# Edge records written 128 rows at a time, and their writes shared out over more stages

## The chip, the cores and the metric

The kernel runs on one core of a Trainium2 chip. The metric is the device time of one execution in microseconds (us). All engines of the core work side by side: TensorE (PE), VectorE (DVE), ScalarE (ACT), GpSimd (POOL) and SyncE (SP). GpSimd issues all indirect DMAs, those that take the row addresses from a column of indices.

## The reference

A graph with 3,125 nodes of 64 features and 103,125 edges sorted by destination goes through four layers, each of the form `x = x + layer(relu(layernorm(x)))`:

```
x = x + gatv2_twice(h, src, dst)                 # 4 heads of 64, then 1 head
x = x + relation_attention(h, src, dst, type)    # softmax over the edges of a node
x = x + gcn_twice(h, edge_weight, src, dst)
x = x + pair_layer(h, src, dst, edge_attr_8)     # the last layer
# pair_layer:
p1 = tanh(p @ pp_W + pp_b)
hid = concat(p1[idx_i], p1[idx_j]) @ pi_W1 + pi_b1
i1 = einsum('ecb,eb->ec', (hid @ pi_W2).reshape(-1, 64, 8), basis)
out = p.at[idx_i].add(tanh(i1 @ ii_W + ii_b))    # idx_i = src, sums over source nodes
```

## The kernel before

The edges come sorted by destination, but the last layer sums over sources. So an early stage, `edge_slots`, finds for every edge its slot in an order by source: 98 windows (`GWINS`) of 32 source nodes, each with room for 9 x 128 edges (`GE` = 1152). For every edge a record of 10 words (`EDGE`: destination, source within its window, 8 basis values) has to be written to row `slot` of the DRAM table `edge_rows`. Only the last stage, `slot_pairs`, reads that table; it waits for all writes first (`wait_put`).

The records lie on chip as `edge_rec`, 125 partitions (`ET`) x 825 tiles (`TILES`) x 10 words, and the slots as `slot`, 125 x 825. One indirect DMA on GpSimd writes one tile, 125 records to 125 scattered rows. That is `put_edges(pool, most)` (L213 to L219): it issues the next `most` tiles of `put_order`. The 825 writes aren't made in one place but spread over the stages between `edge_slots` and `slot_pairs`, each behind or between GpSimd's other work of the stage. The number of each call is written out by hand.

The program is a sequence of stages. Each is a `Stage` that holds a block with one program per engine and ends in a barrier of all engines. The stages in order, with the writes that each issues now:

- `edge_slots` (L3028): VectorE and TensorE rank the edges of 275 sets of 3 tiles in 5 batches of 55 sets. As soon as a batch has its slots (`slotted`), GpSimd issues 50 writes, after each of the first four batches: 200. Ahead of them a DMA clears the table (`cleared`), and VectorE and ScalarE lay out the records (`laid`).
- `dense_records` (L1694): 25 writes, then 20 indirect gathers of the edge lines (L1753), which wait for ten stores of SyncE (`lined`).
- `edge_windows` (L2233): two gathers of 98 rows (L2254).
- `dense_build` (L1816): 125 steps. In each VectorE makes three products or comparisons (L1859, L1866, L1869), GpSimd one product (L1883), followed by one or two writes in turn, and TensorE 20 matmuls (L1900) from them.
- `normalise` (L496), before each layer's tables: mainly VectorE, nothing on GpSimd.
- `node_tables` (L552) for the first attention layer: TensorE, ScalarE and VectorE make rows, SyncE stores them (L635) and waits for their landing, GpSimd makes 85 writes.
- `heads_pass`: 882 gathers of 128 rows (L2361) and the attention arithmetic. Then `finish_heads`, the second `node_tables` with 45 writes, `thirds_pass` with 882 gathers (L2661), `finish_thirds`, `normalise`.
- `dense_softmax` (L1931): 25 steps. In each VectorE finds a maximum and a `diag` of shifts (L2085), TensorE spreads it, VectorE applies it (L2090), ScalarE raises it (L2055), GpSimd multiplies (L1984) and then makes 5 writes.
- `normalise`, `dense_gcn` (L2131): 50 loads of 1.5 MB by SyncE and their matmuls; 130 writes on GpSimd, which has no other work there. `normalise` again.
- `slot_tables` (L3207): `slot_p1` with 10 writes, then node tables with all that are left, 17 now.
- `slot_pairs`: 882 gathers (L3363), the last layer's arithmetic.

## Time and profile before

| | |
|---|---|
| median of 3 runs | 5683.84 us (5679.61 to 5686.3) |
| profiled execution | 5689.51 us, its span 5687.7 us |
| POOL busy | 4052.0 us, 71% of the span |
| PE busy | 4306.7 us, 76% |
| DVE busy | 3070.5 us, 54% |
| mean granted TensorE clock | 0.81 |

The profile records one execution. Its times are us from the span's start unless marked ns. In a group, "idle before" is the time its engine stood still just ahead of its instructions, with what ended the wait; "issue" is time in which the profile shows nothing that was waited for. A name with q, such as POOLq, is the engine's own instruction queue; a wait for PEq, POOLq or DVEq at the start of a stage is a wait at the barrier. `DMA_INDIRECT` on POOL is the time that GpSimd takes to issue one indirect DMA, not the transfer.

### The profile page before, as it was taken

The page shows a single profiled execution, that of the slowest core. Times are in us where ns is not written, and L with a number is a line of the kernel's source. Part 1 is how long each engine was busy: PE and PEld are TensorE (multiplying, and loading weights), DVE is VectorE, ACT ScalarE, POOL GpSimd, SP SyncE. Part 2 cuts the span into 40 slices and gives each one's busy share as a digit, 9 for nine tenths or more (in the row PEclk, how much of TensorE's full clock was granted, in tenths as well). Part 3 has the DMA queues.
Part 4 walks back from the last instruction along what each step waited for, and adds up shares of the span by engine and source line. Part 5 has one row for each costly group of instructions (what it writes and reads, how often), then busy time and mean ns, then how long its engine had stood idle before and what let it go on. Part 6 is the DMA issues. An engine that isn't in the chain of part 4 may idle for free. (4 is left out here: it accounts for less than half of the span.)

```text
span 5687.7 us, 102374 instructions
## 1 busy us (share of the span) xinstructions
PE 4306.7 (76%) x38854; PEld 2883.3 (51%) x38854; DVE 3070.5 (54%) x6010; ACT 1797.7 (32%) x4764; POOL 4052.0 (71%) x3669
## 2 busy tenths in 40 slices
PE   1940899954888888846777777748867599999997
PEld 1940788842555555532222222236656366666665
DVE  4940899933666666622222222269911277777775
ACT  0000444432444444421111111112200255555553
POOL 0587799967777777757777777638865477777774
PEclk9975899967999999975555555558888599999998
DMA  2201244334555555532222232223377222222222
GB/s 71 34 5 33 100 143 155 138 89 112 136 139 138 138 138 137 137 54 53 53 60 58 53 65 53 51 74 115 104 272 300 47 59 60 69 59 65 64 60 58
DMA packets 339734, 532.45 MB, mean 94 GB/s; under 512 B 208656, under 2 KB 239438, under 8 KB 323096
## 3 DMA queue, kind: packets, MB, share of 16 engines
q1 hardware_dynamic: 209353, 312.02, 17.1%
q0 software_dynamic: 128512, 213.37, 16.5%
q8 instruction: 308, 5.05, 0.4%
q14 instruction: 175, 1.43, 0.1%
q10 hardware_dynamic: 1386, 0.58, 0.0%
HBM read 413.06 MB, written 112.00 MB: 92 GB/s over the span
## 5 line engine op out<-in xcount | busy, mean ns | idle before, releaser
L216 POOL DMA_INDIRECT edge_rows<-edge_rec,slot x825 | 1013.9, 1229 | 359.4 <-issue 302.3
L3363 POOL DMA_INDIRECT slot_far<-far_rows,slot_rec x882 | 851.6, 966 | 326.6 <-issue 268.0
L2661 POOL DMA_INDIRECT one_src_rows<-one_rows,win_src x882 | 859.9, 975 | 275.6 <-issue 268.6
L2361 POOL DMA_INDIRECT head_src_rows<-head_rows,win_src x882 | 839.8, 952 | 272.1 <-issue 256.7
L3547 DVE TENSOR_TENSOR slot_z<-slot_ps_rep,slot_hid 128x384 f32<-128x384 f32 x1176 | 573.2, 549 | 301.3 <-PE slot_ps_rep L3406 301.3
L1900 PE MATMUL dense_ps_made<-dense_cell,dense_row 128*128 128x250 f32 x2500 | 548.5, 378 | 24.5 <-POOL dense_cell L1883 15.2
L2381 PE MATMUL head_ps_m<-ident,head_src_rows 128*128 128x128 f32 x1764 | 356.3, 288 | 227.8 <-DMA head_src_rows<-head_rows,win_src 225.4
L1900 PEld LDWEIGHTS dense_ps_made<-dense_cell,dense_row 128*128 128x128 f32 x2500 | 469.1, 190 | 103.8 <-ACT dense_full L1914 36.0
L2512 DVE TENSOR_TENSOR head_pos<-head_ps_m,head_small 128x384 f32<-128x384 f32 x588 | 300.3, 552 | 362.9 <-ACT head_small L2460 344.0
L3416 PE MATMUL slot_ps_y<-slot_z,w_z 128*64 128x192 f32 x4704 | 448.5, 333 | 0.7 <-ACT slot_i L3486 0.7
L2680 PE MATMUL one_ps_m<-ident,one_src_rows 128*128 128x128 f32 x294 | 139.9, 476 | 363.9 <-DMA one_src_rows<-one_rows,win_src 363.9
L2381 PEld LDWEIGHTS head_ps_m<-ident,head_src_rows 128*128 128x128 f32 x1764 | 253.1, 144 | 301.3 <-DMA head_src_rows<-head_rows,win_src 273.5
L2783 DVE TENSOR_TENSOR one_pos<-one_ps_m,one_small 128x384 f32<-128x384 f32 x98 | 54.6, 558 | 639.8 <-ACT one_small L2748 639.8
L2460 ACT ACTIVATE head_small<-head_ps_m 128x384 f32<-128x384 f32 x588 | 254.5, 484 | 406.4 <-PE head_ps_m L2383 406.1
L3416 PEld LDWEIGHTS slot_ps_y<-slot_z,w_z 128*64 128x64 f32 x4704 | 312.1, 137 | 85.7 <-issue 51.8
L2383 PE MATMUL head_ps_m<-head_spread,head_xr 96*128 96x128 bf16 x1764 | 325.3, 223 | 0.0
L1883 POOL TENSOR_TENSOR dense_cell<-dense_same,dense_weight 128x1250 f32<-128x1250 f32 x125 | 285.1, 2281 | 21.2 <-DVE dense_same L1859 18.0
L2022 PE MATMUL soft_ps_flat<-soft_share,soft_aug 125*65 125x125 f32 x1250 | 291.3, 405 | 2.5 <-POOL soft_share L1984 2.5
L1912 ACT COPY dense_full<-dense_ps_made 128x125 f32<-128x125 f32 x625 | 173.9, 278 | 320.9 <-PE dense_ps_made L1900 320.8
L2680 PEld LDWEIGHTS one_ps_m<-ident,one_src_rows 128*128 128x128 f32 x294 | 53.8, 183 | 414.6 <-DMA one_src_rows<-one_rows,win_src 391.4
L2394 PE MATMUL head_ps_e<-head_pos,att_wide 128*64 128x384 f32 x1176 | 258.3, 518 | 0.1
L2747 ACT ACTIVATE one_small<-one_ps_m 128x384 f32<-128x384 f32 x98 | 48.1, 491 | 634.5 <-PE one_ps_m L2686 634.5
(357 smaller groups left out, 9356.8 us busy)
## 6 DMA issues: line engine op xcount, KB each, us to landing
gcn_share<-dense_ew SPq DMA_DIRECT2D x50, 1562.5 KB, 16.1
dense_ew<-dense_full SPq DMA_DIRECT2D x25, 1562.5 KB, 5.6
dense_rel<-dense_full SPq DMA_DIRECT2D x25, 1562.5 KB, 9.6
soft_share<-dense_rel SPq DMA_DIRECT2D x25, 1562.5 KB, 7.0
head_rel_b<-win_rel SPq DMA_DIRECT2D x98, 288.0 KB
one_rel_b<-win_rel SPq DMA_DIRECT2D x98, 288.0 KB, 3.5
head_src_rows<-head_rows,win_src POOLq DMA_INDIRECT x882
one_src_rows<-one_rows,win_src POOLq DMA_INDIRECT x882
```

The lines of the kernel that those rows point to most:

```text
L216: pool.indirect_dma_start(self.edge_rows, bass.IndirectOffsetOnAxis(ap=self.slot[:, t:t + 1], axis=0), self.edge_rec[:, t, :], None, bound ...
L1883: pool.tensor_tensor(cell[n % SLOTS][:, :, :, 1, :], same[:, n % 2, :, :, :], weight[:, c % 2, :, g * WN:(g + 1) * WN].unsqueeze(3).to_bro ...
L1900: mm = pe.matmul(made[w], row[r][:, half, w, :], cell[r][:, half, w, :, :], start=(half == 0), stop=(half == 1))
L2022: mm = pe.matmul(flat_ps[c % 2], aug[:, t, :], share[0:ET, c % RINGS, :, t], start=(t == 0), stop=(t == NT - 1))
L2361: pool.indirect_dma_start(src_rows[:, s, t, :], None, rows, bass.IndirectOffsetOnAxis(ap=core.win_src[:, w, t:t + 1], axis=0)).then_inc(ro ...
L2381: pe.matmul(to, src_rows[:, r, t, 1 + c * (P + 1):(c + 1) * (P + 1)], core.ident[:, :], start=True, stop=False, is_transpose=True)
L2383: mm = pe.matmul(to, xr[:, s, c * P:(c + 1) * P], spread[0:96, s, t * P:(t + 1) * P], start=False, stop=True)
L2512: last = v.tensor_tensor(pos[:, k % 2, c, :], m_ps[k % 2][c], small[:, k % 2, c, :], ALU.max)
L2661: pool.indirect_dma_start(src_rows[:, s, t, :], None, core.one_rows[t % GROUPS % 2], bass.IndirectOffsetOnAxis(ap=core.win_src[:, w, t:t + ...
L3363: pool.indirect_dma_start(far[:, s, t, :], None, core.far_rows, bass.IndirectOffsetOnAxis(ap=rec[:, w % RECS, t, 0:1], axis=0)).then_inc(r ...
L3416: mm = pe.matmul(y_ps[a_ * D:(a_ + 1) * D, :], core.w_z[:, c, :], z[:, k % 2, c, a_ * HALF:(a_ + 1) * HALF], start=(c == 0), stop=(c == 3))
L3547: v.tensor_tensor(z[:, k % 2, r, :], rep[r], hid[:, k % 2, :], ALU.mult).then_inc(z_set, 1)
```

## The change

Three things are changed.

1. `slot` and `edge_rec` get 128 partitions. Each tile gets three spare rows, partitions 125 to 127, with zero records and slots of their own behind the table, which is longer by 32 rows a tile (`SPARE`). `put_edges` therefore writes 128 rows with each DMA.
2. VectorE sets these spare rows at the start of `edge_slots`: it clears partitions 96 to 127 of `edge_rec`, and makes the spare slots with seven rows of up to 128 and one of 825. Its own write of the records' second word and ScalarE's copies wait for that (`spare_set`), since partitions 96 to 124 are written again with the true values.
3. The numbers of writes change. `edge_slots` 50 to 35 for a batch (200 to 140), `dense_records` 25 to 15, first tables 85 to 75, second tables 45 to 35, `dense_gcn` 130 to 135. New ones: `edge_windows` 9, `normalise` 8, 12, 8 and 12 in its four places, `finish_heads` 8, `finish_thirds` 8. The last tables take what is left, 37 in place of 17. The total is 825 as before.

```diff
+SPARE = P - 96
...
-        self.slot = sb("slot", [ET, TILES], I32)
-        self.edge_rec = sb("edge_rec", [ET, TILES, EDGE], I32)
+        self.slot = sb("slot", [P, TILES], I32)
+        self.edge_rec = sb("edge_rec", [P, TILES, EDGE], I32)
...
-        self.edge_rows = dram("edge_rows", [GWINS * GE, EDGE], I32)
+        self.edge_rows = dram("edge_rows", [GWINS * GE + SPARE * TILES, EDGE], I32)
...
-                                    self.edge_rec[:, t, :], None, bounds_check=GWINS * GE - 1, oob_is_err=True
+                                    self.edge_rec[:, t, :], None, bounds_check=GWINS * GE + SPARE * TILES - 1, oob_is_err=True
...
-def normalise(core, tag, h_t):
+def normalise(core, tag, h_t, puts=0):
...
+            @block.gpsimd
+            def _(pool):
+                core.put_edges(pool, puts)
...
-                core.put_edges(pool, 25)
+                core.put_edges(pool, 15)
...
-                core.put_edges(pool, 130)
+                core.put_edges(pool, 135)
...
+                core.put_edges(pool, 9)
...
+                core.put_edges(pool, 8)
...
-        normalise(core, "norm1_win", h_t)
+        normalise(core, "norm1_win", h_t, 8)
...
-                    lambda pool: core.put_edges(pool, 85))
+                    lambda pool: core.put_edges(pool, 75))
...
-                    lambda pool: core.put_edges(pool, 45))
+                    lambda pool: core.put_edges(pool, 35))
...
-        normalise(core, f"norm3_{win}", h_t)
+        normalise(core, f"norm3_{win}", h_t, 12 if dense else 0)
...
-    normalise(core, f"norm4_{win}", None)
+    normalise(core, f"norm4_{win}", None, 8 if dense else 0)
...
-        normalise(core, f"norm5_{win}", h_t)
+        normalise(core, f"norm5_{win}", h_t, 12 if dense else 0)
...
-                        core.put_edges(pool, 50)
+                        core.put_edges(pool, 35)
...
                 act.wait_ge(raw_in, 32)
-                act.copy(core.edge_rec[:, :, 0:1], dst_t[:, :].unsqueeze(2)).then_inc(laid, 1)
+                act.wait_ge(spare_set, 2)
+                act.copy(core.edge_rec[0:ET, :, 0:1], dst_t[:, :].unsqueeze(2)).then_inc(laid, 1)
...
+                v.memset(core.edge_rec[96:P, :, :], 0).then_inc(spare_set, 1)
+                for n in range(0, TILES, P):
+                    v.tensor_scalar(spare[96:P, n:min(n + P, TILES)], core.iota_row[96:P, 0:min(P, TILES - n)], float(SPARE),
+                                    float(GWINS * GE - 96 + SPARE * n), ALU.mult, ALU.add).then_inc(spared, 1)
+                v.wait_ge(spared, -(-TILES // P))
+                v.tensor_scalar(core.slot[96:P, :], spare[96:P, :], core.iota_col[96:P, 0:1], None, ALU.add
+                                ).then_inc(spare_set, 1)
                 v.wait_ge(src_in, 16)
...
                 v.wait_ge(step, 2)
+                v.wait_ge(spare_set, 2)
...
-                            last = v.tensor_scalar(core.slot[:, ts], rank[:, ts], float(GWINS * GE - 1), None, ALU.min)
+                            last = v.tensor_scalar(core.slot[0:ET, ts], rank[:, ts], float(GWINS * GE - 1), None, ALU.min)
```

The `put_edges(pool, 9)` stands at the end of `edge_windows`' GpSimd program, the `put_edges(pool, 8)` in a new one of `finish_heads` and the same of `finish_thirds`.

## Rows read from the trace of the kernel before

**Rows 1.** The page's groups: line, engine, op | busy, mean ns | idle before.

```profile
L216 POOL DMA_INDIRECT edge_rows<-edge_rec,slot x825 | 1013.9, 1229 | 359.4 <-issue 302.3
...
L2361 POOL DMA_INDIRECT head_src_rows<-head_rows,win_src x882 | 839.8, 952 | 272.1 <-issue 256.7
...
L1900 PE MATMUL dense_ps_made<-dense_cell,dense_row 128*128 128x250 f32 x2500 | 548.5, 378 | 24.5 <-POOL dense_cell L1883 15.2
...
L1883 POOL TENSOR_TENSOR dense_cell<-dense_same,dense_weight 128x1250 f32<-128x1250 f32 x125 | 285.1, 2281 | 21.2 <-DVE dense_same L1859 18.0
```

**Rows 2.** Timeline of `edge_slots`: start us, duration us, engine, line.

```profile
123.12 0.17 POOL L3090 MEMSET slots_blank<- 128x90 f32 x1 [41.60 <-POOLq L110]
...
128.69 0.59 DVE L3153 TENSOR_SCALAR slots_at<-slots_src_t 125x825 f32<-125x825 int32 x1 [13.00 <-DMA slots_src_t<-in_src_t]
...
177.92 0.06 DVE L3191 MEMSET slots_most<- 1x1 f32 x1
...
179.07 1.53 POOL L216 DMA_INDIRECT edge_rows<-edge_rec,slot  x1 [55.60 <-issue]
...
350.43 0.06 DVE L3191 MEMSET slots_most<- 1x1 f32 x1
...
482.10 1.22 POOL L216 DMA_INDIRECT edge_rows<-edge_rec,slot  x1 [0.31 <-issue]
487.82 1.16 POOL L1745 MEMSET rec_pad<- 1x1280 int32 x1 [4.50 <-POOLq L3617]
```

**Rows 3.** Timeline of GpSimd: a gather of 125 rows, one of 98.

```profile
558.33 1.21 POOL L1753 DMA_INDIRECT rec_wide<-rel_line,win_at  x1 [0.30 <-issue]
...
581.79 0.96 POOL L2254 DMA_INDIRECT edges_srcs<-src_line,win_at  x1 [0.30 <-issue]
```

**Rows 4.** Timeline of VectorE: a memset of 128 x 1152 words.

```profile
4511.66 1.02 DVE L3555 MEMSET slot_split<- 128x1152 uint32 x1 [0.19 <-issue]
```

**Rows 5.** Timeline of `dense_records`: the last store, the first gather.

```profile
496.77 4.17 SPq L1741 DMA_DIRECT2D rel_line<-rec_nat  x1
...
529.43 1.25 POOL L1753 DMA_INDIRECT rec_ends<-src_line,win_at  x1 [0.31 <-issue]
```

**Rows 6.** DMA busy tenths in 40 slices of 482 to 600 us.

```profile
DMA  0044455200000101133333333330000000712000
```

**Rows 7.** Windows, `dense_build`: us, PE, PEld, DVE, ACT, POOL busy, PEclk, DMA.

```profile
595.00:1177.00 582.00, 548.48 (x2500) 469.06 (x2500) 550.15 (x425) 268.08 (x1250) 518.26 (x313) 0.99 0.39 140
```

**Rows 8.** Timeline of TensorE inside `dense_build`.

```profile
704.84 8.70 PE L1900 MATMUL dense_ps_made<-dense_cell,dense_row 128*128 128x250 f32 x40 [0.33 <-POOL dense_cell L1883]
```

**Rows 9.** SyncE's waits in the first node tables: us, times, longest.

```profile
SPq L571 <- PEq L571: 19.3, 1, 19.3
...
SPq L571 <- DMA gat_win<-tab_win_part: 13.4, 1, 13.4
```

**Rows 10.** SyncE's longest wait in the second node tables.

```profile
SPq L571 <- DMA gat_win<-tab_win_part: 7.5, 1, 7.5
```

**Rows 11.** Timeline of `dense_softmax`: one product, the `diag` beside it.

```profile
3862.83 5.72 POOL L1984 TENSOR_TENSOR soft_share<-soft_share,soft_term 125x3125 f32<-125x3125 f32 x1 [0.31 <-ACT soft_term L2055]
...
3867.26 1.36 DVE L2085 TENSOR_SCALAR soft_diag<-ident,soft_shift 125x125 f32<-125x125 f32 x1
```

**Rows 12.** DMA queues during `dense_gcn`: packets, MB, share of 16 engines.

```profile
q1 hardware_dynamic: 7200, 80.00, 91.2%
q0 software_dynamic: 4160, 0.80, 2.7%
```

**Rows 13.** Timeline: `norm4`, the start of `dense_gcn`, the last tables' start.

```profile
4151.92 1.82 DVE L512 TENSOR_REDUCE norm_mean<-x 125x25 f32<-125x1600 f32 x1 [1.65 <-PEq L110]
...
4163.99 0.18 DVE L2209 TENSOR_SCALAR gcn_half<-has_edges 125x25 f32<-125x25 f32 x1 [0.75 <-PEq L110]
4164.80 1.21 POOL L216 DMA_INDIRECT edge_rows<-edge_rec,slot  x1 [20.83 <-issue]
...
4428.82 0.42 POOL L621 MEMSET slot_uv_part<- 125x384 bf16 x1 [2.62 <-POOLq L110]
```

More of the change, by code:

```diff
@@ L2830, in finish_heads, with _ @@
         with nc.Block() as block:
+            @block.gpsimd
+            def _(pool):
+                core.put_edges(pool, 8)
             @block.tensor
@@ L2865, in finish_thirds, with _ @@
         with nc.Block() as block:
+            @block.gpsimd
+            def _(pool):
+                core.put_edges(pool, 8)
             @block.scalar
@@ L3058, in edge_slots @@
         blank = st.sb("blank", [P, GTILES, EDGE])
+        spare = st.sb("spare", [P, TILES])
         at = st.sb("at", [ET, TILES])
@@ L3070, in edge_slots @@
         run = [st.bank(f"run{i}")[0:ET, 0:COLS] for i in range(2)]
-        src_in, raw_in, blank_set, cleared, step, hot_set, counted, ranked, moved, slotted, laid = (
-            st.sem(n) for n in ("src_in", "raw_in", "blank_set", "cleared", "step", "hot_set", "counted", "ranked",
+        spare_set, spared, src_in, raw_in, blank_set, cleared, step, hot_set, counted, ranked, moved, slotted, laid = (
+            st.sem(n) for n in ("spare_set", "spared", "src_in", "raw_in", "blank_set", "cleared", "step", "hot_set", "counted", "ranked",
                                 "moved", "slotted", "laid"))
-        edge_f = core.edge_rec[:, :, :].bitcast(F32)
+        edge_f = core.edge_rec[0:ET, :, :].bitcast(F32)
         with nc.Block() as block:
```

## The prediction, made before the changed kernel was run

> **What bounds the kernel now.** I began with the page's groups: the write of edge records (L216, `put_edges`) is GpSimd's costliest group, 825 instructions of 1229 ns, against 952 ns for each of the 882 gathers of the heads pass [rows 1]. I then read GpSimd's timeline to see where the 825 stand and, stage by stage, which engine finishes last, since every `Stage` ends in a barrier. What the reader should see is that one line has different worth in different stages. I counted 200 writes in `edge_slots`, 25 in `dense_records`, 188 in `dense_build`, 85 in the first node tables, 45 in the second, 125 in `dense_softmax`, 130 in `dense_gcn`, 10 in `slot_p1` and 17 in the last tables.
>
> In `edge_slots` VectorE is through just after 350 us, but the last write starts at 482.10 and the next stage at 487.82 [rows 2]: some 130 us belong to GpSimd alone. Inside the attention passes GpSimd issues one gather behind the other; nothing of the change touches them.
>
> **The price of a write.** A write of 125 rows starts every 1.52 us (1.22 and a gap of 0.30). Gathers of other row counts bound the new price: one of 125 rows takes 1.21 us, one of 98 rows 0.96 [rows 3], one of 128 rows 0.95 [rows 1]. So 125 is the dear one, and not for its length; direction hardly counts either, since the 125-row gather costs what the 125-row write costs. I take 0.97 + 0.30 = 1.27 us for a write of 128 rows. The lower bound is the heads gather's 0.952 + 0.30 = 1.25. The upper one is a price by rows, 1.52 x 128/125 = 1.56. No row shows a 128-row write, hence both stay.
>
> The Trainium skill (DMA: Bandwidth & Descriptors, the section on why a DMA increments its semaphore by 16) says that the generator takes the largest number of engines up to 16 that divides the outer dimension: 5 for 125, 14 for 98, 16 for 128. That orders the three rows as they are, and by it the sum would be the one below.
>
> **Stage by stage.**
> - `edge_slots`, VectorE. It now clears 32 partitions x 8250 words, makes seven rows of up to 128 and one of 825 before its first step at 128.69. The nearest memset does 1152 words in 1.02 us [rows 4], so about 7.3 us; with 7 x 0.2 and 0.6, some 9 us from about 123.2 (GpSimd's first work there is at 123.12) to 132.2, of which the wait for `src_t` covers all but 3.5. Bounds: 0 (twice the memset rate) and 9. ScalarE's copies wait for a load that lands later, and hide it.
> - `edge_slots`, GpSimd. First write at 179.07 + 3.5 = 182.6; batches come 43.3 us apart ((350.43 - 177.92)/4), 35 writes need 44.5, so it issues without a break: 182.6 + 1.8 + 139 x 1.27 = 360.9, less the gap of 0.3. VectorE ends near 355, so GpSimd still ends last by a little. With the same 4.5 us to the next stage it starts at 365.1 instead of 487.8: **-122.7**. This is two thirds of the sum.
> - `dense_records`. The 20 gathers follow directly on the 25 writes (first at 529.43), and need ten stores to have landed; the last of those is issued at 496.77 for 4.17 us, and the DMA digits, 2.95 us each, fall off by about 505 [rows 5, 6]. 15 writes end near 510, still later: 25 x 1.52 - 15 x 1.27 = **-19.0**.
> - `dense_build`. The two steps of a pair carry three writes: 2 x 2.28 + 3 x 1.5 = 9.1 us of GpSimd [rows 1], just what two of 125 steps take, 582/62.5 = 9.3 with fill and drain. Each pair sheds 0.75. But TensorE is busy 548.5 of 582 us, VectorE 550.2 [rows 7], and TensorE's idle time is only 24.5 [rows 1]. An unbroken run of 40 matmuls, two steps, takes 8.70 behind a wait of 0.33 [rows 8]: 4.35 us a step against (8.70 + 0.33)/2 = 4.52 now; over 125 steps that is 21. VectorE's three operations and its two copies stand close behind, so not all of it will come. I take **-16**, bounds -5 and -22: TensorE becomes the bound.
> - First node tables. GpSimd would shed 85 x 1.52 - 75 x 1.27 = 34, but SyncE waits only 19.3 us for the barrier after its own stores have landed [rows 9]: it is next. -19.3, and -4 because each write occupies the DMA engines for less while those stores (13.4 us to land at the end) drain: **-23**. Bounds -17 and -28.
> - Second tables. SyncE is already last: it waits for the landing of its stores (7.5 us) and not for the barrier [rows 10]. The 24 us that they shed are worth only less crowding: **-3** (0 to -8).
> - `dense_softmax`. GpSimd's product follows on ScalarE's exponential, for which it has waited 0.31 us [rows 11]; and that hangs on VectorE's `diag`, which ends (3868.62) with the product before it (3868.55). The circle product, diag, shift, exponential holds no write. 5 x 0.25 saved per step becomes idle time: **-0.5** for the first steps.
> - `dense_gcn`. 135 x 1.27 = 171 us lies inside 227. The loads of `gcn_share` take 91.2% of the DMA engines, the writes 2.7% [rows 12]; at less than half of that, **-3** (0 to -5).
> - The stages that receive writes. After a last write GpSimd idles 2.62 us until the next stage, and it begins 0.8 us into a stage (4164.80 against 4163.99) [rows 13]. The stage of `norm4` lasts 12.1 us (4151.92 to 4163.99): 0.85 + 8 x 1.27 - 0.3 + 2.6 = 13.3, so +1.2. In the same way +0.8 at `norm5`, +0.3 at `norm3`, +1.3 behind `edge_windows`' two gathers; `norm1`, `finish_heads` and `finish_thirds`, which last longer, should cover theirs. Sum **+3.8** (0 to +12). `slot_p1`, 10 writes, is bound by them: **-2.5**. The last tables get 37 instead of 17, 47 us, inside SyncE's stores, which run 30 us past them.
>
> Here a rule speaks against the change. VectorE's `diag` is a 125 x 125 operation that took 1.36 us and ended with GpSimd's product: the two exclude each other there [rows 11]. The Trainium skill (SBUF — State Buffer, Who interferes with whom) says that VectorE in a two-port mode and GpSimd lock each other out for a whole instruction. By it the writes newly put beside normalisations could wait for VectorE's fast operations, and the stages would overrun by more than +3.8; that is rival 3.
>
> Sum: -122.7 - 19.0 - 16 - 23 - 3 - 0.5 - 3 + 3.8 - 2.5 = **-186**. The profiled execution took 5689.5 us (span 5687.7), so 5503.5; the median of the runs lies 5.7 lower, so **5498 us**.
>
> **Rivals.**
> 1. *The price stays near 1.52 to 1.56* and only the sharing out works. At 1.52: slots -304 + 140 x 1.52 + 3.5 = -88, records -15, first tables -15, the rest of the savings gone, receiving stages +12: -106, so **5578**. For it: no row shows a 128-row write. Against it: the gathers of 98 and 128 rows [rows 1, 3]. 0.07.
> 2. *Every write that is saved counts*: dense -47, first tables -34 - 4, second -24, softmax -31 in place of -16, -23, -3 and -0.5 adds 98 to the 186, so **5400**. For it: in `dense_build` and the first tables GpSimd does end last. Against it are the rows of the stages [rows 7 to 11]. 0.03.
> 3. *The receiving stages, or `dense_build`, go worse.* Each of the 65 writes in receiving stages is held up by some 0.4 us, so those stages grow by 25 rather than 4, and `dense_build` saves 0 because VectorE's small copies meet GpSimd's product more often: -186 + 21 + 16 = -149, so **5535**. 0.10.
> 4. *Slower than before: a scattered write of 128 rows is dearer than one of 125.* The place is L216 itself, as the spare rows of a tile lie side by side and more engines write small pieces. Above 1.52 us all of `dense_build` (188 writes), the softmax from 1.58 on (125) and the receiving stages pay, while the slots stage still gains 304 - 3.5 - 140 p. At 1.7 us: +62 and +13 against -34, -15, -23 and a few: nothing is left, so 1.7 is the point that decides. At 1.8 it is **5741**. Against it: gathers of 128 rows at 0.95 [rows 1]. 0.03.
>
> **Numbers.** The forecast has 0.77. Its terms' bounds, not all at their ends at once, give about -160 to -205, that is 5479 to 5524; the range reaches towards rivals 3 and 2: 5468 to 5540, which leaves out rivals 1, 2 and 4 and a little of the forecast's own spread. What a measurement of this kernel can tell from no change is 0.2%, 11 us. Slower has rival 4's 0.03; no change has 0.01, the part of rival 1 in which the price climbs to almost exactly 1.7; faster has what is left of the other cases, 0.96.
>
> **What the changed profile would show.** L216 at about 0.97 us mean, 1.27 between starts. VectorE's first step on `src_t` near 132, last write of `edge_slots` near 360, `dense_records` from 365. GpSimd no longer follows itself in `dense_build`, which lasts about 566 us, and TensorE's idle time there nearly goes. In the first tables SyncE's wait for the barrier is gone. In the softmax the steps are as long as before, with more idle time ahead of the product. What would make it wrong above all is the price: each 0.1 us on it moves the slots stage by 14 us. Second is a stage in which another engine than the one I name ends last.

## The result, and the profile of the changed kernel

The changed kernel takes 5546.47 us, median of 4 runs (5543.79 to 5549.03); the kernel before took 5682.98 in the same runs (5679.61 to 5686.3). The ratio is 0.976 [0.9745, 0.9774]: faster by 136.5 us. The forecast was 5498 us with a range of 5468 to 5540. The direction was right; the time lies 6 us above the range, and about a quarter of the forecast gain is missing. The profiled execution took 5547.36 us, its span 5545.5, against 5689.51 and 5687.7 before: -142.2 where the sum said -186. The mean granted TensorE clock was 0.82 (0.81 before).

The page's groups after, answering to [rows 1] (line, engine, op | busy, mean ns | idle before):

```profile
L217 POOL DMA_INDIRECT edge_rows<-edge_rec,slot x825 | 853.3, 1034 | 412.3 <-issue 222.8
...
L2367 POOL DMA_INDIRECT head_src_rows<-head_rows,win_src x882 | 845.4, 958 | 290.9 <-issue 256.9
...
L1905 PE MATMUL dense_ps_made<-dense_cell,dense_row 128*128 128x250 f32 x2500 | 544.7, 378 | 18.6 <-DVE dense_row L1874 10.8
...
L1888 POOL TENSOR_TENSOR dense_cell<-dense_same,dense_weight 128x1250 f32<-128x1250 f32 x125 | 284.9, 2279 | 45.9 <-DVE dense_same L1864 44.6
```

A write fell from 1229 to 1034 ns on average, not to 970. The line's own answer tells why a mean misleads here: minimum, median and maximum (the three numbers in ns, ahead of the first and last start in us) are far apart.

```profile
L217 POOL DMA_INDIRECT edge_rows<-edge_rec,slot x825: 975/982/2668, 185.2 to 4330.3; - x165
```

The median, 982 ns, is near the forecast price of 970. Something makes some of the writes longer, up to 2668 ns. The timeline of `edge_slots` (start us, duration us, engine, line), answering to [rows 2], shows where first:

```profile
125.81 6.93 DVE L3168 MEMSET edge_rec<- 32x8250 int32 x1 [9.22 <-issue]
132.78 1.02 DVE L3170 TENSOR_SCALAR slots_spare<-iota_row 32x128 f32<-32x128 f32 x7
...
134.51 0.59 DVE L3176 TENSOR_SCALAR slots_at<-slots_src_t 125x825 f32<-125x825 int32 x1
...
187.12 0.46 DVE L3196 TENSOR_REDUCE slots_rank<-slots_ps_run 125x3 f32<-125x294 f32 x1
187.50 0.46 DVE L3165 TENSOR_TENSOR slots_hot<-iota_row,slots_own 125x294 bf16<-125x294 f32 x1
...
189.11 1.19 POOL L217 DMA_INDIRECT edge_rows<-edge_rec,slot  x1 [0.30 <-issue]
...
384.90 0.98 POOL L217 DMA_INDIRECT edge_rows<-edge_rec,slot  x1 [0.30 <-issue]
390.68 1.15 POOL L1750 MEMSET rec_pad<- 1x1280 int32 x1 [4.80 <-POOLq L3641]
```

In the kernel, SBUF holds the tiles made with `sb`, and PSUM the banks that TensorE's matmuls write, made with `bank`. While VectorE alternates a comparison of two SBUF operands (L3165) with a reduction out of PSUM (L3196), a write takes 1.19 us, median 1187 ns; after VectorE's end, around 354 us, it takes 0.98. The last write ends at 385.88 rather than at 360.6.

Stage by stage, in us, from the first work of one stage to that of the next; "sum" is the forecast's term:

| stage | before | after | difference | sum |
|---|---|---|---|---|
| `edge_slots` | 364.7 | 266.6 | -98.1 | -122.7 |
| `dense_records` | 92.0 | 73.3 | -18.7 | -19.0 |
| `dense_build` | 582.2 | 570.7 | -11.6 | -16 |
| first tables | 138.1 | 119.9 | -18.2 | -23 |
| second tables | 75.4 | 74.1 | -1.4 | -3 |
| `dense_softmax` | 404.5 | 405.4 | +0.8 | -0.5 |
| `dense_gcn` | 228.8 | 210.6 | -18.2 | -3 |
| seven receiving stages | 112.2 | 125.3 | +13.2 | +3.8 |
| `slot_p1` | 18.4 | 15.5 | -2.8 | -2.5 |
| three gather passes | 3440.9 | 3451.8 | +10.9 | 0 |
| all others | 229.7 | 231.6 | +1.9 | 0 |

The "seven receiving stages" are those that had no writes before: `edge_windows`, `finish_heads`, `finish_thirds` and the four normalisations (`norm1`, `norm3`, `norm4`, `norm5`). What the window of `dense_build` shows after, answering to [rows 7] (us, then busy PE, PEld, DVE, ACT, POOL, PEclk, DMA share, GB/s):

```profile
481.70:1052.30 570.60, 544.68 (x2500) 466.36 (x2500) 540.10 (x425) 267.92 (x1250) 473.60 (x313) 0.99 0.36 143
```

SyncE's waits in the first tables, answering to [rows 9] (us, times, longest): the wait for the barrier is gone, as forecast, and it is SyncE's own landing that ends the stage.

```profile
SPq L576 <- DMA gat_win<-tab_win_part: 12.3, 1, 12.3
...
SPq L576 <- PEq L576: 0.2, 1, 0.2
```

The DMA queues during `dense_gcn`, answering to [rows 12]: the writes' share fell from 2.7% to 1.9%, and the loads' rate rose.

```profile
DMA packets 11544, 81.06 MB, mean 388 GB/s; under 512 B 5120, under 2 KB 5120, under 8 KB 5120
## 3 DMA queue, kind: packets, MB, share of 16 engines
q1 hardware_dynamic: 7200, 80.00, 91.8%
q0 software_dynamic: 4320, 0.70, 1.9%
```

The same view of the kernel before has this mean:

```profile
DMA packets 11384, 81.16 MB, mean 359 GB/s; under 512 B 4310, under 2 KB 4960, under 8 KB 4960
```

And `norm4`, answering to [rows 13], a stage that VectorE used to end alone:

```profile
4023.38 0.98 POOL L217 DMA_INDIRECT edge_rows<-edge_rec,slot  x1 [0.30 <-issue]
4023.48 1.83 DVE L517 TENSOR_TENSOR h<-x,norm_mean 125x1600 f32<-125x1600 f32 x1
4024.66 1.50 POOL L217 DMA_INDIRECT edge_rows<-edge_rec,slot  x1 [0.30 <-issue]
4025.34 1.82 DVE L519 TENSOR_TENSOR norm_sq<-h 125x1600 f32<-125x1600 f32 x1
4026.47 1.55 POOL L217 DMA_INDIRECT edge_rows<-edge_rec,slot  x1 [0.30 <-issue]
4027.20 1.82 DVE L521 TENSOR_REDUCE norm_var<-norm_sq 125x25 f32<-125x1600 f32 x1
4028.32 0.98 POOL L217 DMA_INDIRECT edge_rows<-edge_rec,slot  x1 [0.30 <-issue]
...
4029.95 1.82 DVE L527 TENSOR_TENSOR h<-h,norm_rstd 125x1600 f32<-125x1600 f32 x1
4030.90 2.02 POOL L217 DMA_INDIRECT edge_rows<-edge_rec,slot  x1 [0.30 <-issue]
4031.81 0.99 DVE L529 TENSOR_SCALAR h<-h 125x1600 f32<-125x1600 f32 x1
4033.23 0.98 POOL L217 DMA_INDIRECT edge_rows<-edge_rec,slot  x1 [0.30 <-issue]
4036.39 0.80 SPq L2163 DMA_DIRECT2D gcn_share<-dense_ew  x2
```

The subtraction (L517), the square (L519) and the last product (L527) each take two operands from SBUF; the clamp (L529) takes one and is fast, 0.99 us where the others of the same size take 1.82. Two writes beside two-operand work take 1.5 us, the one that starts in the product and runs through the clamp takes 2.02, the one beside the reduction L521 takes 0.98. VectorE is done at 4032.80; the last write ends 1.4 us later, and the stage with it.

### The profile page after: what moved, and what is told of

It reads as the page before. It is cut to its first block and busy times, and to the rows that moved or that the text cites. A ratio compares the mean times of both kernels' runs of the same rounds, so it can differ in the third digit from the quotient of the medians.

```text
span 5545.5 us, 102385 instructions
## 1 busy us (share of the span) xinstructions
PE 4302.5 (78%) x38854; PEld 2882.1 (52%) x38854; DVE 3068.5 (55%) x6019; ACT 1795.4 (32%) x4764; POOL 3901.2 (70%) x3669
## 3 DMA queue, kind: packets, MB, share of 16 engines
q1 hardware_dynamic: 209353, 312.02, 17.2%
## 5 line engine op out<-in xcount | busy, mean ns | idle before, releaser
L217 POOL DMA_INDIRECT edge_rows<-edge_rec,slot x825 | 853.3, 1034 | 412.3 <-issue 222.8
L1905 PE MATMUL dense_ps_made<-dense_cell,dense_row 128*128 128x250 f32 x2500 | 544.7, 378 | 18.6 <-DVE dense_row L1874 10.8
L1905 PEld LDWEIGHTS dense_ps_made<-dense_cell,dense_row 128*128 128x128 f32 x2500 | 466.4, 190 | 96.8 <-ACT dense_full L1919 35.2
L1888 POOL TENSOR_TENSOR dense_cell<-dense_same,dense_weight 128x1250 f32<-128x1250 f32 x125 | 284.9, 2279 | 45.9 <-DVE dense_same L1864 44.6
```

Of the source, the lines that this page charges most:

```text
L217: pool.indirect_dma_start(self.edge_rows, bass.IndirectOffsetOnAxis(ap=self.slot[:, t:t + 1], axis=0), self.edge_rec[:, t, :], None, bound ...
L1888: pool.tensor_tensor(cell[n % SLOTS][:, :, :, 1, :], same[:, n % 2, :, :, :], weight[:, c % 2, :, g * WN:(g + 1) * WN].unsqueeze(3).to_bro ...
L1905: mm = pe.matmul(made[w], row[r][:, half, w, :], cell[r][:, half, w, :, :], start=(half == 0), stop=(half == 1))
```

## The experiments

The first two undo one half of the change each, on one chip.

**e1: 128 rows and their spare rows, with the numbers of writes as before.** In short:

```diff
-                        core.put_edges(pool, 35)
+                        core.put_edges(pool, 50)
...
-        normalise(core, "norm1_win", h_t, 8)
+        normalise(core, "norm1_win", h_t)
```

and so with every other number.

> The writes carry 128 rows, but their numbers in each stage are those of the kernel before. Theory A (a 128-row write takes 0.98 us alone and 1.19 us while VectorE runs operations with two SBUF inputs, as it does all through the ranking): in edge_slots the writes start every 1.49 us until VectorE is through near 354 us and every 1.285 us after, so 200 of them end near 465 us and the stage is some 19 us shorter than before; with records -6, dense_build -12, first tables -18, second -1, dense_gcn -18, slot_p1 -3 the whole is about 77 us faster than before, near 5606 us. Theory B (the price is 1.285 us everywhere in edge_slots and the 25 us missing there come from elsewhere): edge_slots -42, whole near 5583 us. For dense_gcn: if its unforeseen gain of 18 us comes from the smaller DMA load of a 128-row write, it is there in this kernel too, if from the placement it is not.

Measured: 5639.3 us against 5699.23, ratio 0.9899 [0.9883, 0.9914], -59.9 us. `edge_slots` takes 347.8 us, only 16.9 less than before. Its writes have a median of 1187 ns while VectorE works and 984 after. This is what theory A says of the stage. `dense_gcn` takes 212.6 us, so its gain of 16 to 18 us belongs to the 128 rows and not to the placement. The whole is 17 us short of theory A: the three gather passes are 18.9 us longer than in the kernel before and the second tables 6.

**e2: only the sharing out, with 125 rows.** The spare rows are gone, and every number is the changed kernel's:

```diff
-        self.slot = sb("slot", [P, TILES], I32)
-        self.edge_rec = sb("edge_rec", [P, TILES, EDGE], I32)
+        self.slot = sb("slot", [ET, TILES], I32)
+        self.edge_rec = sb("edge_rec", [ET, TILES, EDGE], I32)
```

> The writes are shared out as in the changed kernel, but carry 125 rows, and VectorE's setting of the spare rows is gone. The price in edge_slots stays 1.52 us with or without VectorE beside it, so 140 writes end near 392 us: -91; records -15, first tables -15, the stages that receive writes +20 (+12 from the price alone, more if 125-row writes are also held up beside VectorE), dense_gcn 0 if its gain is that of the 128 rows: near 5582 us. The rival, in which dense_gcn gained from the placement, has it 18 us lower, near 5564 us, and dense_gcn at 211 us instead of 229.

Measured: 5601.81, ratio 0.9833 [0.9818, 0.9848], -97.4 us; `dense_gcn` stays at 229.7. Its row of a 125-row write inside the comparisons:

```profile
300.91 1.21 POOL L217 DMA_INDIRECT edge_rows<-edge_rec,slot  x1 [0.30 <-issue]
```

The two halves give -59.9 and -97.4, together 157 where the whole gave 136.5, because in part they save the same time. The first tables shrink by 17.6 us in e1, by 16.8 in e2 and by no more than 18.2 with both; `edge_slots` by 16.9 and 91.2, and by 98.1 with both. And the rows explain what I misread. A 125-row write takes 1207 ns beside VectorE and 1207 ns alone; a 128-row write takes 1187 beside it and 984 alone. In the stage where I had two thirds of the gain, the new form was worth 20 ns a write until VectorE had ended.

The 125-row write isn't free of such waits. The seven receiving stages grow by 30.7 us in e2, against 13.2 in the changed kernel and 20 expected. In e2's `norm4` the writes have a mean of 1658 ns; the one that starts in the product and runs through the clamp shows it best:

```profile
4062.76 3.03 POOL L217 DMA_INDIRECT edge_rows<-edge_rec,slot  x1 [0.30 <-issue]
```

Beside the short comparisons, 0.46 us each, the 125-row form shows nothing; beside operations of 1.8 us it does.

**e3: the comparison's one operand moved to PSUM.** This takes away what I suspected of holding the writes, and leaves VectorE's work as long as it was:

```diff
+        iota_ps = st.bank("iota")[0:ET, 0:GWINS]
...
-                    v.tensor_tensor(hot[:, i % HOT, :, :], core.iota_row[0:ET, 0:GWINS].unsqueeze(1).to_broadcast(shape),
+                    v.tensor_tensor(hot[:, i % HOT, :, :], iota_ps.unsqueeze(1).to_broadcast(shape),
```

> The changed kernel, but the row of window numbers that VectorE compares with in each of the 275 ranking steps lies in PSUM, so the comparison has one SBUF input instead of two. If two SBUF inputs are what holds up the writes, a write beside it takes 0.98 us again instead of 1.19, the 140 writes end near 365 us or a little later (35 writes need 45 us, a batch comes every 43) and the time falls by 15 to 24 us, to about 5525 us. If it is VectorE's being busy at all, the writes stay at 1.19 us and the time at 5546 us. If the comparison itself gets slower from PSUM, the batches come later than 42.4 us apart.

Measured: 5537.25, ratio 0.9719 [0.9706, 0.9732]. The write beside the comparison is as short as the one alone, and the comparison itself takes what it took (454 to 457 ns):

```profile
187.71 0.45 DVE L3200 TENSOR_REDUCE slots_rank<-slots_ps_run 125x3 f32<-125x294 f32 x1
188.08 0.45 DVE L3167 TENSOR_TENSOR slots_hot<-slots_ps_iota,slots_own 125x294 bf16<-125x294 f32 x1
188.24 0.98 POOL L217 DMA_INDIRECT edge_rows<-edge_rec,slot  x1 [0.30 <-issue]
...
369.25 1.16 POOL L1750 MEMSET rec_pad<- 1x1280 int32 x1 [4.80 <-POOLq L3645]
```

`edge_slots` takes 246.2 us in place of 266.6. The -20.5 us of this one operand account for most of the +24.6 that this term missed. Of the 4.2 left, 1.7 are the later first write and 2.2 the price, which is 0.98 and not 0.97.

**e4: the price by the number of rows.** In `dense_gcn`, where nothing else is on GpSimd and VectorE hardly works, nine widths take turns:

```diff
-                core.put_edges(pool, 135)
+                core.put_edges(pool, 135, (128, 127, 126, 125, 124, 120, 112, 96, 64))
```

Where a tile is written with fewer than 125 rows its last records are left out.

> The 135 writes of dense_gcn, where VectorE hardly works, carry 128, 127, 126, 125, 124, 120, 112, 96 and 64 rows in turn; the rows left out of a tile are not written, so those edges are missing from the last layer. If the issue time follows how the rows divide over up to 16 engines, 128, 112, 96 and 64 rows are all near 0.98 us or less, 120 (15 engines) about the same, 126 (14) too, 125 (5) near 1.22, 124 (4) more than 125, and 127 (1) by far the dearest. If it follows the number of rows, it falls evenly from 128 to 64 and 127, 126 and 124 lie beside 128.

Measured, one turn of nine, in that order:

```profile
4059.75 1.01 POOL L218 DMA_INDIRECT edge_rows<-edge_rec,slot  x1 [0.30 <-issue]
4061.07 2.59 POOL L218 DMA_INDIRECT edge_rows<-edge_rec,slot  x1 [0.31 <-issue]
4063.96 1.02 POOL L218 DMA_INDIRECT edge_rows<-edge_rec,slot  x1 [0.30 <-issue]
4065.28 1.21 POOL L218 DMA_INDIRECT edge_rows<-edge_rec,slot  x1 [0.30 <-issue]
4066.80 1.35 POOL L218 DMA_INDIRECT edge_rows<-edge_rec,slot  x1 [0.30 <-issue]
4068.45 1.01 POOL L218 DMA_INDIRECT edge_rows<-edge_rec,slot  x1 [0.30 <-issue]
4069.76 0.97 POOL L218 DMA_INDIRECT edge_rows<-edge_rec,slot  x1 [0.30 <-issue]
4071.04 0.94 POOL L218 DMA_INDIRECT edge_rows<-edge_rec,slot  x1 [0.31 <-issue]
4072.29 0.92 POOL L218 DMA_INDIRECT edge_rows<-edge_rec,slot  x1 [0.30 <-issue]
```

127 rows cost 2.59 us, twice what 125 cost, and 126 only 1.02. Among 64, 96, 112 and 128 rows the price rises slowly, from 0.92 to 1.01; between 124 and 128 the count orders nothing. The rule of the Trainium skill that the prediction cited (DMA: Bandwidth & Descriptors, the section on why a DMA increments its semaphore by 16) gives 16, 1, 14, 5, 4, 15, 16, 16 and 16 engines for these nine; the trace agrees with it in order, 1 engine 2.59, 4 engines 1.35, 5 engines 1.21, 14 or more 1.02 and less. The sizes of the packets bear the counts out for all but 127: a write of 128 rows moves its records in 16 packets of 320 bytes, one of 126 in 14 of 360, one of 125 in 5 of 1000, one of 124 in 4 of 1240; one of 127 shows two packets, of 2560 and 2520. The price forecast was sound for a write with nothing beside it. As a whole `dense_gcn` took 230.5 us with these mixed widths: the 18 us that the changed kernel had gained there were gone.

**e5: the writes taken out of the receiving stages** and given to stages with room:

```diff
-        normalise(core, f"norm3_{win}", h_t, 12 if dense else 0)
+        normalise(core, f"norm3_{win}", h_t)
...
-                core.put_edges(pool, 135)
+                core.put_edges(pool, 153)
```

Likewise none in `edge_windows`, `finish_thirds`, `norm4` and `norm5`, 11 in `dense_records`, 87 and 49 in the tables, 6 in `slot_p1`.

> The changed kernel with 49 writes taken out of edge_windows, finish_thirds and the normalisations before the softmax, the GCN and the last tables, 4 out of dense_records and 4 out of slot_p1, and put where GpSimd was through long before the stage's end: first tables 87 in place of 75, second 49 in place of 35, dense_gcn 153 in place of 135, last tables 50 in place of 37. If the receiving stages were longer because of the writes, they return to their lengths before: edge_windows 15.7, finish_thirds 17.2, the normalisations 18.1, 12.1 and 17.7 us, together 13 us less; dense_records 4 to 5 less if its ten stores have landed by then, slot_p1 4 to 5 less; the tables and dense_gcn as long as now. Sum about -22 us against the changed kernel, so a ratio to the kernel before of about 0.972. If the cover in the tables and dense_gcn isn't real (stores or loads slowed by more writes), those stages grow and the gain is gone.

Measured: 5534.39, ratio 0.973 [0.9715, 0.9745]. `edge_windows`, `finish_thirds`, `norm3`, `norm4` and `norm5` return to 15.9, 17.2, 18.0, 12.1 and 17.8 us, within 0.2 of the kernel before. `dense_gcn` carries 153 writes without growing (210.7), so it had the room. `dense_records` and `slot_p1` are 5.4 and 4.1 us shorter than in the changed kernel, the first tables 2.4 longer; expected were 22 us less in all, and the spans of the two profiles differ by 17.7.

**e6: e5's places and e3's operand, with 32 writes a batch.**

```diff
-                        core.put_edges(pool, 35)
+                        core.put_edges(pool, 32)
...
-                core.put_edges(pool, 135)
+                core.put_edges(pool, 158)
```

> The moves of the kernel above, the window numbers in PSUM, and 32 writes for a batch in place of 35 (the 12 left over in dense_gcn, 5, and the last tables). edge_slots then ends with VectorE, near 356 us of its 123 to 356: 233 us instead of 246; with the rest the kernel should be 33 us faster than the one with PSUM alone (ratio 0.9719), so a ratio of about 0.966. If 64 writes beside VectorE's fast operations still delay the batches, less.

Measured: 5499.17 us (5494.52 to 5501.9), ratio 0.9667 [0.9654, 0.9681]. It is 35.2 us below e5 on the same chip and the fastest of all kernels here. `edge_slots` takes 232.6 us, and at last it is VectorE that ends it:

```profile
350.45 0.98 POOL L217 DMA_INDIRECT edge_rows<-edge_rec,slot  x1 [0.30 <-issue]
...
352.92 0.15 DVE L3226 TENSOR_TENSOR span<-span,slots_most 1x1 int32<-1x1 int32 x1
...
355.50 1.15 POOL L1750 MEMSET rec_pad<- 1x1280 int32 x1 [4.07 <-POOLq L3640]
```

**e7: the longer DRAM table alone,** as a candidate for the gather passes, which had grown by 10.9 us: e2 with the table of the changed kernel.

```diff
-        self.edge_rows = dram("edge_rows", [GWINS * GE, EDGE], I32)
+        self.edge_rows = dram("edge_rows", [GWINS * GE + SPARE * TILES, EDGE], I32)
```

> The kernel with 125-row writes shared out as in the changed kernel, but the DRAM table edge_rows longer by the spare rows, which are never written. In all kernels with 128-row writes the median gather of heads_pass took 953 to 957 ns and the pass 1134 to 1138 us, in both with 125-row writes 949 ns and 1127 to 1128 us. If that comes from where the tables lie in DRAM, this kernel shows 953 ns or more and a pass of 1134 us or more; if it comes from the writes themselves, 949 ns and 1128 us.

Measured: 5588.35 in one run, medians of the gathers 946, 944 and 944 ns, the heads pass 1124.7 us. The longer table is not it.

**e8: mean and reciprocal deviation of `normalise` in PSUM,** e3's remedy tried on a receiving stage:

```diff
-        mean, var, std, rstd = (st.sb(n, [ET, NT]) for n in ("mean", "var", "std", "rstd"))
+        both = st.bank("both")[0:ET, :]
+        mean, rstd = both[:, 0:NT], both[:, P:P + NT]
```

> The changed kernel with the mean and the reciprocal deviation of normalise in PSUM, so that the subtraction and the last product have one SBUF input; the square (twice the same SBUF input) and the fast clamp after it stay. If two SBUF inputs are what holds a write up, the write that starts inside the subtraction takes 0.98 us instead of 1.50, the one inside the square stays at 1.55, and the one that took 2.03 beside the product and the clamp shrinks but not to 0.98, since the clamp is a fast operation; the normalisations get shorter by 1 to 1.5 us each. If VectorE's work on SBUF at all holds writes up, nothing changes.

Measured: 5551.19 in one run. In `norm4`:

```profile
4026.67 1.82 DVE L519 TENSOR_TENSOR h<-x,norm_ps_both 125x1600 f32<-125x1600 f32 x1
4027.83 0.99 POOL L217 DMA_INDIRECT edge_rows<-edge_rec,slot  x1 [0.30 <-issue]
4028.52 1.82 DVE L521 TENSOR_TENSOR norm_sq<-h 125x1600 f32<-125x1600 f32 x1
4029.12 2.08 POOL L217 DMA_INDIRECT edge_rows<-edge_rec,slot  x1 [0.30 <-issue]
...
4035.00 0.99 DVE L531 TENSOR_SCALAR h<-h 125x1600 f32<-125x1600 f32 x1
4035.38 1.47 POOL L217 DMA_INDIRECT edge_rows<-edge_rec,slot  x1 [0.30 <-issue]
```

The write inside the subtraction, 1.50 us in the changed kernel, takes 0.99 once one operand comes from PSUM; the one inside the square, whose operands both still lie in SBUF, takes 2.08. It is the operands, but not they alone: the write that starts in the clamp (L531 here), which reads one tile from SBUF, takes 1.47 and ends 0.9 us behind it. As the other writes now meet the square and the clamp at a worse moment, the stages shrink by little: `norm3` 19.8 against 21.6, `norm4` 14.5 against 15.1, `norm5` 20.1 against 20.6. Moving the writes away (e5) is the better cure.

**e9 and e10: 128 rows only after the heads pass has begun, or only before it.** The first 435 writes are those ahead of that pass. They and e11 ran on one chip.

```diff
+            w = ET if self.put_sofar < 435 else P
...
+                                    self.edge_rec[0:w, t, :], None, bounds_check=GWINS * GE + SPARE * TILES - 1, oob_is_err=True
```

e10 has `P` and `ET` the other way round.

> The changed kernel, but the first 435 writes, all those ahead of heads_pass, carry 125 rows (the spare rows of those tiles stay unwritten; no edge is missing), the 390 behind it 128. If the 4 to 8 ns that every gather of heads_pass is longer in kernels with 128-row writes come from what the writes before the pass leave behind, heads_pass has the 949 ns and 1127 us of the 125-row kernels here, and slot_pairs, behind the 128-row writes, 955 ns and 1154 us. If they come from something fixed in the program, all passes are as in the changed kernel.

> The reverse: the 435 writes ahead of heads_pass carry 128 rows, the 390 behind it 125. If what the writes leave behind counts, heads_pass has a median gather of 953 to 957 ns and 1133 us or more, and dense_gcn is back at 229 us. If only the last kind of write before a pass counts, slot_pairs has the 947 ns and 1151 us of the 125-row kernels; if the mere number of transfers so far counts, it may lie anywhere between.

**e11: the kernel before once more, and e12: the changed kernel with 125 rows in all writes** (`w = ET`).

> The kernel before, unchanged, so that its stages are profiled on the same chip as the two kernels beside it. heads_pass near 1127 us with a median gather of 949 ns, slot_pairs near 1151 us; the second tables and thirds_pass show whether their spread between runs (74 to 82 us, 1160 to 1170 us) belongs to the chip.

> Left from the changed kernel: the tiles and the table with their spare rows, VectorE's setting of them, all sharing out. Undone: every one of the 825 writes has 125 rows. The question is the gathers of the three attention and pair passes, whose median was 953, 952 and 955 ns in the kernel whose late writes alone have 128 rows, and 953, 952 and 944 ns in the one whose early writes alone have them. Theory A, what is left by the writes made before a pass decides it: 946, 944 and 944 ns here, heads pass about 1125 us. Theory B, the tiles of 128 partitions or the longer program that sets the spare rows decide it for the heads and thirds passes: 953 and 952 ns there, and 944 ns in the last pass. As to the whole time both expect about 5604 us on this chip or a little less: the sharing out alone took 5601.8, with 3.5 us more for the spare rows in edge_slots and 5 us less in the first tables than that.

Measured, one run each, 5593.32, 5589.93, 5701.48 and 5604.53 us. The stages in us, the gathers of the three passes as medians in ns:

| kernel | `edge_slots` | `dense_gcn` | heads | thirds | last pass |
|---|---|---|---|---|---|
| after | 266.6 | 210.6 | 953 | 952 | 955 |
| e9, 128 rows late | 278.9 | 213.0 | 953 | 952 | 955 |
| e10, 128 rows early | 266.1 | 227.5 | 953 | 952 | 944 |
| e12, 125 rows | 276.7 | 228.4 | 946 | 944 | 944 |
| e11, before | 366.1 | 229.1 | 946 | 944 | 944 |

Two things follow. The gain of `dense_gcn` goes with the rows of the writes made inside it: with 125 rows it is gone although everything else stays (e10's DMA queues there: 359 GB/s again, and 0.83 MB of the writes' traffic in place of 0.70, for the same 135 writes of fewer rows):

```profile
DMA packets 11544, 81.20 MB, mean 359 GB/s; under 512 B 4445, under 2 KB 5120, under 8 KB 5120
...
q0 software_dynamic: 4320, 0.83, 2.9%
```

And the gathers' 7 to 11 ns go with 128-row writes, not with the tiles or the code that fills the spare rows (e12 has both and the short gathers). In the last pass it is the writes after the heads pass that count. What earlier writes leave behind can't be the whole reason: in e9 the heads gathers take 953 ns although every write so far had 125 rows. How a write that comes later lengthens them stays open. It isn't confined to gathers: the 125-row writes of `edge_slots` have a median of 1214 ns in e9 and e11 and of 1204 in e12, so some 10 ns of an issue vary with the program in a way that no run here sorts out. And 3 ns say nothing, since the kernel before gave 949 in one execution and 946 in another.

e11 also sizes what one execution can tell. Its second tables took 84.5 us and its thirds pass 1165.5, against 75.4 and 1162.3 in the other profile of the same kernel; differences of a few us in those two stages mean nothing here.

## Why the prediction was wrong, step by step

**The step that failed** is the price in the term of `edge_slots`: "139 x 1.27". The price was right for a write alone (0.98 + 0.30 measured, 0.97 + 0.30 forecast) and wrong for a stage in which VectorE has four fifths of the writes beside it: 1.19 + 0.30. It cost 22.7 us of the last write's end (385.9 against 360.6, less the 2.6 of a later start). Of these, 21 are the 115 writes beside VectorE, whose mean is 1164 ns against 981; e3 returned 20.5 by moving one operand. The prediction weighed the rule that VectorE and GpSimd can lock each other out of SBUF at the softmax's `diag` and at the receiving stages. It never asked it of `edge_slots`, where the writes of 125 rows showed none of it: 1.21 us beside the comparisons as alone. That this was a mask and no absence is my reading: e2's 125-row writes are held beside longer operations, up to 3.03 us, so beside the short ones the longer issue may hide the wait inside itself. No run opened one up.

The prediction took from the Trainium skill (SBUF — State Buffer, Who interferes with whom) only what it says of the two-port modes. The same section also says that a VectorE instruction with two SBUF inputs contends with a GpSimd instruction that reads SBUF, and the Trainium skill (GPSIMD Engine Reference, Key points) names both cases too. By this L3165 counts and L3196, which reads PSUM, doesn't; e3 and e8 agree, 1.19 against 0.98 us and 1.50 against 0.99. The section on SBUF further infers that a `tensor_tensor` doesn't hold up the generation of DMA descriptors. Here the issue of an indirect DMA beside one took 1.19 us against 0.98, and the measurement decides; which part of the issue was held isn't shown.

**The other terms.**
- *First write in `edge_slots`* at 185.18, 2.6 late: VectorE began the memset at 125.81 and not at 123.2, and 0.9 of this is a stage that began later. Its length, 6.93 us, and that of the small rows were nearly right. The batches' distance was misworked: (350.43 - 177.92)/4 is 43.1 and not 43.3, and it measured 42.4 in the changed kernel. Nothing hung on it, as 35 writes took longer than that.
- *`dense_records`* -18.7 against -19.0, and *`slot_p1`* -2.8 against -2.5: right, the price alone sets them.
- *`dense_build`* -11.6 against -16: GpSimd ceased to be the bound and waits 44.6 us for VectorE's `dense_same`, as said; but TensorE did not become it alone. Its idle time fell from 24.5 only to 18.6, now mostly behind VectorE's `dense_row`. The bounds (-5 and -22) held it.
- *First tables* -18.2 against -23: SyncE's wait for the barrier gave 19.1 of its 19.3, the landing 1.1 where I had 4.
- *Receiving stages* +13.2 against +3.8. This is rival 3 in part: by their means the 65 writes were held up by 0.26 us each in place of 0.4, and `norm1` and `finish_heads` covered theirs. Rival 3 blamed VectorE's fast operations; the clamp is one, but the two-operand work did more. The mean in `norm4` is 1248 ns, in `finish_thirds`, where no clamp stands, 1786. e5 shows that the whole of it belongs to the writes. The parts that the prediction lists for this term (1.2, 0.8, 0.3, 1.3) add up to 3.6 and not 3.8.
- *`dense_gcn`* -18.2 against -3, in the kernel's favour. I took the writes' 2.7% of the engines as all that they cost. The loads went from 359 to 388 GB/s when that share fell by 0.8 points. Neither share told what the writes did to the loads.
- *The gather passes* +10.9 against nothing: the heads pass +7.3, the others +1.0 and +2.6. 882 x 4 ns of the median is 3.5 us of the first; the rest isn't assigned, and a few us of it are no more than two executions of one kernel differ by (1126.9 and 1123.8 us for the heads pass before).
- *Softmax* +0.8 against -0.5 and *second tables* -1.4 against -3: no gain, as forecast.

The misses against the kernel are 24.6 + 9.4 + 10.9 + 4.8 + 4.4, and some 5 us of small ones; those for it 15.2: together the 44 us between -186 and -142. Rival 1 fell in e4 and, beside VectorE's comparisons, came nearly true (1.49 against 1.52); rivals 2 and 4 fell everywhere. The range failed because I gave the price's upper bound to one case of 0.07, as if a write had one price. It has one for each neighbour on VectorE.

## What to carry to other kernels

Price an instruction of GpSimd separately for each neighbour on VectorE, and look at what the neighbour reads: where it takes two operands from SBUF, put one in PSUM or move GpSimd's work away; a fast one-operand operation such as the clamp holds a write too. A contention that a slow form doesn't show may be hidden in its slowness, and turn up as the bound of the faster form. Choose the rows of an indirect DMA by how they divide (e4), and give spare work to stages whose engine is really idle rather than to short ones that VectorE fills.

## What the runs showed of the hardware that I had not expected

- **127 rows cost 2.59 us of issue, 126 cost 1.02, 128 cost 1.01, 124 cost 1.35** (e4).
- **The form of 0.8 MB of writes moves the rate of 80 MB of loads.** In `dense_gcn`, 130 to 135 writes of 128 rows go with 382 to 388 GB/s and 210 to 213 us, as many of 125 rows with 355 to 359 GB/s and 227 to 230 us. The 125-row writes move more bytes for fewer records (0.83 against 0.70 MB), but the bytes aren't the reason: e6's 158 writes of 128 rows move 0.82 MB there, and the rate is 385 GB/s.
- **A write is held only by some moments of VectorE's work.** In `norm4` the one at 4023.38 lay in the subtraction for 0.88 us and took 0.98, the next took 1.50. The longest write took 2.67 us, in `finish_thirds`:

```profile
3575.80 2.67 POOL L217 DMA_INDIRECT edge_rows<-edge_rec,slot  x1 [32.97 <-PEq L2875]
```

- **Each of a pass's 882 gathers takes some 7 to 11 ns more in programs with 128-row writes** (medians of 952 to 955 against 944 and 946 ns in e9 to e12), even where the writes come later. Open.
